# Two bottleneck blocks on one core: start, moments, quad 0's 1x1 and the end in another order

### What is the reference?

```python
# block zero, batch norm (bn) with the statistics of this batch
t = relu(bn(conv1x1(x, w1) + b1, g1, be1))
t = relu(bn(conv3x3(t, w2) + b2, g2, be2))
t = bn(conv1x1(t, w3) + b3, g3, be3)
x = relu(x + softplus(residual_scale)[0] * t)
# block one, no batch norm, scalars for biases
t = conv1x1(x, w1) + bias1b[0]
t = conv3x3(t + bias2a[0], w2) + bias2b[0]
t = conv1x1(t + bias3a[0], w3) + bias3b[0]
x = relu(t * rscale[0] + rbias[0] + x)
```

### What was edited?

It has four parts that share helpers.

**Start.** Unit 0's FP32 tiles are multiplied in the order 1, 0, 3, 2. Unit 1 goes as the later units do, with one FP32 tile and nine fp32r passes; TILED gains 1, and the splits of unit 1 stand first on ScalarE and VectorE. Units 1 and 2 are loaded as four DMAs each, with a semaphore for each tile.

**Moments.** ScalarE normalises its second quad (quad 2) ahead of the first copy of transposes, and its third and fourth after batches 3 and 6; VectorE rectifies its second quad (quad 3) right after the first, and its third after batch 3.

**Quad 0.** conv_a of quad 0 becomes three fp32r passes for each unit and tile. GpSimd makes both halves of y's quad 0 (a0h, a0l) after the low half of the weights. The low halves of block one's 3x3 weights go behind `scale_ready` on GpSimd, and those of conv_d's weights behind quad 3's halves.

**End.** TensorE takes the last quad's products 2 and 3 first, then quad 6's conv_d with product 0 behind its first tile and product 1 behind its last, and then the last quad's conv_d by units: unit 15, four tiles, then unit 14, four tiles. VectorE and ScalarE follow by units. Quad 5 is stored as two units, quad 6 as four tiles, unit 15 as two pairs of tiles, unit 14 as a pair and two single tiles.

```diff
-        TILED = (2, 3, 4, U - 1)
+        TILED = (1, 2, 3, 4, U - 1)
+        def tile_landed(u, c):
+            if u < 3:
+                return (x0_loaded, x1_loaded, x2_loaded)[u][c], 16
+            return landed(u)
...
-            return {... Q - 2: (SZ, SX, SY, SW), Q - 1: (SZ, SX, SY, SW)}.get(q, (SZ,) * CT)[c]
+            return {... Q - 2: (SZ, SX, SZ, SX), Q - 1: (SW, SZ, SX, SY)}.get(q, (SZ,) * CT)[c]
@@ SP
-            for u in range(1, XQ):
-                load_x(u)
+            for u in range(1, 3):
+                for c in range(CT):
+                    sync.dma_start(x[:, u, c, :], x_in[:, u, c, :]).then_inc(tile_landed(u, c)[0], 16)
+            load_x(3)
...
-            for q in range(Q - 2):
+            for q in range(Q - 3):
                 sync.wait_ge(y_ready, 2 * q + 2)
                 sync.dma_start(out[:, 2 * q:2 * q + 2, :, :], x[:, 2 * q:2 * q + 2, :, :]).then_inc(out_stored, 16)
...
+            for u in (U - 6, U - 5):
+                sync.wait_ge(y_ready, u + 1)
+                sync.dma_start(out[:, u, :, :], x[:, u, :, :]).then_inc(out_stored, 16)
+            for c in range(CT):
+                sync.wait_ge(y_ready, U - 4 + c + 1)
+                sync.dma_start(out[:, U - 4:U - 2, c, :], x_quad(Q - 2, c)).then_inc(out_stored, 16)
+            finished = U - 4 + CT
+            for u, tiles in ((U - 1, (0, 2)), (U - 1, (2, 4)), (U - 2, (0, 2)), (U - 2, (2, 3)), (U - 2, (3, 4))):
+                finished += tiles[1] - tiles[0]
+                sync.wait_ge(y_ready, finished)
+                sync.dma_start(out[:, u, tiles[0]:tiles[1], :], x[:, u, tiles[0]:tiles[1], :]).then_inc(out_stored, 16)
@@ GpSimd
             split_low(wc[1][:, :, :], raw3[:, :, :], wc[0][:, :, :]).then_inc(wcl_ready, 1)
+            pool.wait_ge(a2_act, 2)
+            chain(nc.gpsimd.tensor_copy(a0h[:, :, :], pair(y[:, 0, :])))
+            split_low(into_padded(a0l), pair(y[:, 0, :]), a0h[:, :, :]).then_inc(a0_ready, 1)
...
             low_a2(1)
+            pool.wait_ge(scale_ready, 1)
+            nc.gpsimd.tensor_tensor(ul_outer, outer, uh_outer.bitcast(F32), ALU.subtract)
...
@@ ScalarE
+            split_high(1)
             for u in range(2, U):
                 split_high(u)
...
             normalise2_first()
+            normalise2(ACT_RELU[1])
             for i in range(BATCHES):
                 turned_high(i)
-                if i == 0:
-                    normalise2(ACT_RELU[1])
-                if i == 2:
+                if i == 3:
                     normalise2(ACT_RELU[2])
-                if i == 4:
+                if i == 6:
                     normalise2(ACT_RELU[3])
...
+            def finish_unit(i, k):
+                for c in range(CT):
+                    act.wait_ge(sum_ready, CT * (Q - 1 + i) + c + 1)
+                    tile = x[:, U - 2 + k, c, :]
+                    nc.scalar.activation(tile, tile, ACT.Relu, bias=bias_y[:, 0:1]).then_inc(y_ready, 1)
@@ VectorE
             rectify2(0)
+            rectify2(1)
             for i in range(BATCHES):
                 turned_low(i)
-                if i in (1, 4):
-                    rectify2(1 + i // 4)
+                if i == 3:
+                    rectify2(2)
...
+            def t2_unit(i, k):
+                dve.wait_ge(m_done, 4 * (Q - 1) + 3 + i)
+                dve.wait_ge(t2_ready, Q)
+                part = slice(k * N, k * N + N)
+                nc.vector.scalar_tensor_tensor(t2f[:, part], ps[:, slot_m(Q - 1, 1 - k), 0:N], -1.0 if k else 1.0, t2f[:, part],
+                                               ALU.mult, ALU.add).then_inc(unit_ready, 1)
@@ TensorE
-                for c in range(CT if u < 2 else 1):
+                for i, c in enumerate((1, 0, 3, 2) if u == 0 else (0,)):
+                    pe.wait_ge(*tile_landed(u, c))
...
             def conv_a(q, c):
                 if q == 0:
-                    whole(slot_a(q, c), raw3[:, c, :], (y_unit(0), y_unit(1)), True, True).then_inc(a_done, 1)
+                    pe.wait_ge(wcl_ready, 1)
+                    pe.wait_ge(a0_ready, 1)
+                    low = into_padded(a0l)
+                    for k in range(2):
+                        last = three(slot_a(q, c) + k, wc, c, a0h[:, k, :], low[:, k, :], True, True)
+                    last.then_inc(a_done, 1)
                     return
...
-            for k in range(4):
-                conv_m(Q - 1, k)
-            for c in range(CT):
+            conv_m(Q - 1, 2)
+            conv_m(Q - 1, 3)
+            conv_d(Q - 2, 0)
+            conv_m(Q - 1, 0)
+            for c in range(1, CT):
                 conv_d(Q - 2, c)
-            for c in range(CT):
-                conv_d(Q - 1, c)
+            conv_m(Q - 1, 1)
+            for i, k in enumerate((1, 0)):
+                for c in range(CT):
+                    conv_d_unit(i, k, c)
```

More of the change, by code:

```diff
@@ L722, in gather1 @@
                 nc.vector.bn_stats(stats[:, u, :], y_unit(u)).then_inc(stats_done, 1)
+            split_low(1)
             for u in range(2, U):
@@ L1113, in unit1 @@
                     pe.wait_ge(y1_ready, u - XS + 1)
+                for i, c in enumerate((1, 0, 3, 2) if u == 0 else (0,)):
+                    pe.wait_ge(*tile_landed(u, c))
+                    last = nc.tensor.matmul(ps[:, bank, 0:N], raw[:, c, :], x[:, u, c, :], start=i == 0, stop=u == 0 and i == CT - 1)
                 if u > 0:
-                    pe.wait_ge(*landed(u))
-                for c in range(CT if u < 2 else 1):
-                    if u == 0:
-                        pe.wait_ge(x0_loaded[c], 16)
-                    last = nc.tensor.matmul(ps[:, bank, 0:N], raw[:, c, :], x[:, u, c, :], start=c == 0, stop=u < 2 and c == CT - 1)
-                if u >= 2:
                     for c in range(1, CT):
@@ L1134, in _ @@
             unit1(0)
-            unit1(1)
             pe.wait_ge(w1l_ready, 1)
-            for u in range(2, U):
+            for u in range(1, U):
                 unit1(u)
@@ L1334, in conv_d, with conv_d_unit @@
                         pe.wait_ge(sum_ready, CT * q - 1 if c == 0 else CT * q + 1)
[L1335 to L1341 removed]
                 else:
[L1343 removed]
+                    pe.wait_ge(sum_ready, CT * q - 1 + c)
                 high, low = halves_t2(q)
[L1345 to L1350 removed]
+                tile(slot_d(q, c), wd, c, high, low, True, True, (t2l_ready, q + 1)).then_inc(d_done, 1)
+            def conv_d_unit(i, k, c):
+                if c == 0:
+                    pe.wait_ge(unith_ready, i + 1)
+                    pe.wait_ge(unitl_ready, i + 1)
+                if i == 0:
+                    pe.wait_ge(*((t2_ready, Q), (sum_ready, CT * (Q - 2) + 3), (sum_ready, CT * (Q - 2) + 4), (unit_ready, 2))[c])
+                part = slice(k * N, k * N + N)
+                high, low = halves_t2(Q - 1)
+                three(slot_d(Q - 1, c) + k, wd, c, high[:, part], low[:, part], True, True).then_inc(d_done, 1)
             for c in range(CT):
```

131 lines of the change are left out of this document (67 added, 64 removed).

### What did one profiled run look like?

One profiled execution on the slowest core, in us unless ns is written; L12 is line 12 of the kernel. 1 busy time (PEld: TensorE's weight loads), 2 busy tenths in 40 slices (PEclk: granted clock), 3 DMA queues, 4 the chain that ended last, 5 costly groups with the idle time before them and its releaser, 6 DMA issues.

```text
span 280.5 us, 3933 instructions
## 1 busy us (share of the span) xinstructions
PE 269.4 (96%) x1482; PEld 249.7 (89%) x1482; DVE 236.0 (84%) x379; ACT 196.2 (70%) x266; POOL 32.6 (12%) x33
## 2 busy tenths in 40 slices
PE   7999999999999998999999999999999999999990
PEld 3588886999999967978898999999999999999990
DVE  1488897999999768699899799897997997979591
ACT  3477863789768659579795854976958849283683
POOL 0000003000000049826000202002002000000000
PEclk9999999999999999999999999999999999999997
DMA  7999904100000010000000000050050130522287
GB/s 249 417 426 424 419 24 138 63 0 2 0 0 0 2 39 0 2 0 1 2 0 0 2 0 0 4 229 0 2 229 0 68 163 0 231 116 115 86 331 272
DMA packets 6818, 28.44 MB, mean 101 GB/s; under 512 B 912, under 2 KB 3472, under 8 KB 5904
## 3 DMA queue, kind: packets, MB, share of 16 engines
q1 hardware_dynamic: 6512, 27.79, 24.9%
q10 hardware_dynamic: 288, 0.40, 0.4%
HBM read 15.35 MB, written 12.85 MB: 101 GB/s over the span
## 4 chain that ended last, share of the span: by engine, by line
PE 88%; DVE 4%; ACT 3%; DMA 1%; issue 0%; ACTq 0%; SPq 0%; DVEq 0%
PE ps L1161 34%; PE ps L1147 20%; PE ps L1150 10%; PE ps L1128 8%; PE ps L1119 6%; PE ps L1232 4%; ACT x L619 2%; PE ps L1215 2%; PE ps L1209 2%; DMA x<-x_dram 1%; PE ps L1101 1%; DVE x L1002 1%; DVE x L960 1%; ACT at L536 0%; PE ps L1261 0%
## 5 line engine op out<-in xcount | busy, mean ns | idle before, releaser
L574 ACT ACTIVATE x<-x,shift 128x784 f32<-128x784 f32 x32 | 30.1, 948 | 12.7 <-DVE x L960 12.4
L960 DVE SCALAR_TENSOR_TENSOR x<-ps,scale,x 128x784 f32<-128x784 f32 x32 | 32.7, 1031 | 1.0 <-PE ps L1150 0.8
L965 DVE TENSOR_TENSOR xl<-x,xh 128x784 fp32r<-128x784 f32 x28 | 26.9, 996 | 7.8 <-ACT xh L581 7.8
L1161 PE MATMUL ps<-vh,wu0h 128*128 128x364 f32 (+1 forms) x96 | 32.2, 335 | 0.3 <-ACT vh L480 0.3
L1161 PE MATMUL ps<-vh,wu0l 128*128 128x364 f32 (+1 forms) x96 | 32.0, 333 | 0.0
L1161 PE MATMUL ps<-vh,wu1l 128*128 128x364 f32 (+1 forms) x96 | 32.0, 333 | 0.0
L1161 PE MATMUL ps<-vh,wu1h 128*128 128x364 f32 (+1 forms) x96 | 31.9, 333 | 0.0
L1002 DVE SCALAR_TENSOR_TENSOR x<-ps,scal,x 128x784 f32<-128x784 f32 x31 | 31.5, 1029 | 0.0
L1161 PE MATMUL ps<-vl,wu0h 128*128 128x364 f32 (+1 forms) x96 | 30.8, 334 | 0.0
L581 ACT ACTIVATE xh<-x 128x1568 fp32r<-128x1568 f32 x14 | 21.1, 1510 | 2.5 <-PE ps L1150 2.4
L1161 PE MATMUL ps<-vl,wu1h 128*128 128x364 f32 (+1 forms) x96 | 21.6, 333 | 0.0
(11 more groups left out here) (216 smaller groups left out, 703.2 us busy)
## 6 DMA issues: line engine op xcount, KB each, us to landing
x<-x_dram SPq DMA_DIRECT2D x15, 784.0 KB, 7.8
out_dram<-x SPq DMA_DIRECT2D x6, 1568.0 KB, 5.2
out_dram<-x SPq DMA_DIRECT2D x7, 392.0 KB, 3.7
raw<-w_dram SPq DMA_DIRECT2D x1, 1088.0 KB, 5.5
raw<-w_dram SPq DMA_DIRECT2D x1, 576.0 KB, 8.6
raw<-w_dram SPq DMA_DIRECT2D x2, 256.0 KB, 3.1
x<-x_dram ACTq DMA_DIRECT2D x2, 196.0 KB, 3.9
x<-x_dram SPq DMA_DIRECT2D x2, 196.0 KB, 4.2
```

Of the source, the lines that this page charges most:

```text
L574: nc.scalar.activation(x_quad(q, c), x_quad(q, c), ACT.Relu, bias=shift3[:, c:c + 1]).then_inc(x1_ready, 1)
L960: nc.vector.scalar_tensor_tensor(x_quad(q, c), ps[:, bank:bank + 2, 0:N], scale3[:, c:c + 1], x_quad(q, c), ALU.mult, ALU.add).then_inc(s_ ...
L965: nc.vector.tensor_tensor(pair(xl[:, c, :]), x_quad(q, c), pair(xh[:, c, :]).bitcast(F32), ALU.subtract).then_inc(xl_ready, 1)
L1161: return nc.tensor.matmul(by_row(ps[:, bank, 0:N])[:, :, a:RW - b], wu[part][:, TILE[k] + dw, :], by_row(v[:, k, :])[:, :, b:RW - a], star ...
```

### How fast was the old version?

| | us |
|---|---|
| median of 3 runs | 281.67 (281.3 to 282.41) |
| profiled execution | 282.2 |
| span of it in the profile (first to last event) | 280.5 |
| TensorE busy | 269.4 (96%) |
| VectorE busy | 236.0 (84%) |
| ScalarE busy | 196.2 (70%) |
| GpSimd busy | 32.6 (12%) |
| granted TensorE clock, mean | 0.993 |

### What happened to the run time?

Faster: a run takes 1.2% less time than it did.

The changed kernel takes **278.43 us** (median of 4, 278.35 to 278.49); the kernel before took 281.61 beside it (281.3 to 282.41). The ratio is 0.9883, 95% interval 0.9862 to 0.9903: 3.2 less, where 4.6 less was forecast (277.1, range 275.3 to 279.5). Every direction was right and the sum was 1.4 too large. In the pair of profiled executions the difference is larger, 282.2 to 278.35 (spans 280.5 and 276.5), since that execution of before was one of its longer ones.

A forecast was written before the change was run, and what follows sets the result against it. TensorE was taken as the bound, with 88% of the span. Start 1.3, moments 1.0, quad 0 0.9 and end 1.4 sum to 4.6, taking the median 281.67 to 277.1; range 275.3 to 279.5.

The forecast's parts named there:

- which caps the gain near 2.0: Start: with an early clock rise, TensorE runs into unit 5's low halves, ready at 18.70, limiting the gain to about 2.0.
- the missing stand: Start: TensorE's 0.86 stand before its first tile disappears, so the clock may rise before 10.21; start term taken as 1.3.
- the place named as the tightest, quad 7: Moments stage: least slack at quad 7, put at 112.1 on ScalarE, with its transposes at 112.3 on TensorE.
- 0.28 more of loose time up to 116.83: Moments stage: besides the 0.98 before 107.74, another 0.28 of TensorE's time up to the stage's end may go.
- TensorE doesn't wait for the first sum behind the scale: Quad 0's last 1x1: TensorE needs VectorE's first sum at 122.3 and comes at 122.9, so no wait.
- the room before the next sum covers the second: Block one's first low halves: slack before VectorE's next sum hides the second being slowed by GpSimd; both slow costs 0.7 more.
- Rival (2): GpSimd's traffic cuts quad 0's term to 0.2 and the moments stage gives 0.5: 278.3; chance 0.10.
- the rule cited there: Shared SBUF interfaces: GpSimd collides with VectorE instructions reading two SBUF inputs, slowing both first low halves; quad 0's term 0.2.
- the move of the weight differences behind the scale: GpSimd's subtractions, 1.9 each, run from 121.3 to about 131, hidden because block one's first 3x3 comes some 20 behind the scale.
- The backlog: End: fewer output stores queue behind the last Relu, last bytes near 277.2 instead of 278.56; span ends 1.4 earlier.
- (3): The start gives nothing because loads with short rows land late: 278.4; chance 0.06.
- Rival (5): Slower: TensorE, idle for unit 1's splits, keeps 1.2 GHz; held until 24, the kernel takes 284; chance 0.03.

The follow-up runs named there:

- w_late: Changed kernel with the load of the 3x3's weights issued behind unit 11 of x instead of unit 9; 277.69 us.
- u_start: Changed kernel with the start of the kernel before (unit 0's tiles in order, unit 1 as four FP32 tiles, units 1 and 2 loaded whole); 278.64 us.
- tiled: Changed kernel with the 3x3's weights loaded behind unit 11 and units 5, 6, 7, 12, 13, 14 also split tile by tile; 276.91 us.
- m1_early: tiled with the last quad's product 1 behind quad 6's second tile instead of its fourth, VectorE's and ScalarE's work for the last unit moved along; 276.98 us.
- warm13: Kernel before with 13 warming matmuls instead of 10; 281.0 us, ratio 0.9999.
- halfwarm: Kernel before with each warming matmul of 392 columns cut into two of 196; 280.45 us, ratio 0.9959.
- u_quad0: Changed kernel with conv_a of quad 0 back in FP32 and GpSimd's order of before; 279.13 us.
- w_ahead: Changed kernel with GpSimd's low halves of the 3x3's weights right behind quad 1's low half, and conv_d's ahead of quad 3's halves; 279.89 us.
- u_end: Changed kernel with the end of before (products 0 to 3, quad 6, quad 7 whole, quad 5 stored whole); 279.42 us.
- a_start: Kernel before with the new start alone; 281.64 us, ratio 1.0015.

### Why was the prediction right, and where it was too large?

**Start (1.3 taken; 0.88 in the pair of profiles, 0.2 in the median).** The first matmul came at 4.57 as forecast, the clock rose before 10.2, and the low half of unit 5 was a cap, at 1.84 left of 2.33 gained up to there. The step that failed is "which caps the gain near 2.0": I had taken that landing for the only one in the way. Unit 10 is the next: it landed at 27.9 instead of 27.0 and cost 0.56 more. The 3x3's weights stand ahead of it in both kernels (w_late, which moves them behind unit 11, ends the first 1x1 0.61 earlier), so they do not make the difference. The profiles show a load of instructions there, which begins at 24.96 in the changed kernel and at 26.93 in before. DMA queues of the changed kernel between 24 and 26, and of before between 26 and 28:

```profile
q8 instruction: 1, 0.02, 3.4%
```

```profile
q8 instruction: 1, 0.02, 3.2%
```

In before and u_start it comes behind unit 10's landing or just ahead of it, and unit 11 is late instead (2.6 to 2.7 behind unit 10 where the others follow by 1.9); in the nine other profiles with the weights behind unit 9 it comes at 23.9 to 25.2, and unit 10 lands at 27.8 to 28.2. No run moved this load by itself.

Another 0.39 goes in the chain from the first 1x1's end to the 3x3 (4.83 for 4.44). Most of it is one place, VectorE's step L801 in the changed kernel (in before, L759, it takes 0.22 and nothing stands idle ahead of it):

```profile
45.63 0.31 DVE L801 SCALAR_TENSOR_TENSOR gr<-r,std,half_g 128x1 f32<-128x1 f32 x1 [0.26 <-DVE r L799]
```

The idle 0.26 stands in all eight profiles with the new start and its five units by tiles, and neither in the four with the old start nor in tiled and m1_early; its cause is open.

I also took one execution for the kernel. Before's executions differ by up to 2, its profile has the late rise, and where the old start's clock rises early (warm13, halfwarm) the new start gains nothing by the end of the first 1x1 and starts the 3x3 0.3 later, so the median gain is far below that of a pair. My reason for the early rise, the missing stand, is not borne out.

**Moments (1.0 taken; 0.72 and 0.8).** TensorE begins the first moments where I put them and the rectified quad is not waited for. The end came 10.1 behind the start, not 9.6. Of the time lost 0.1 is at the place named as the tightest, quad 7: ScalarE's copies stand in a row there, and one cycle of TensorE takes 1.02 where the others take 0.91 (111.56 to 112.58). 0.11 more is in the last thirteen moments (2.05 for 1.94). The other 0.3 is the term "0.28 more of loose time up to 116.83": a cycle of four moments and four transposes takes 0.91 in both kernels, so there was none to gain. Mis-sized within its ends.

**Quad 0 (0.9 taken; 0.60 and 0.7).** The passes saved 0.97, as worked out. Two steps failed in part, and TensorE waited twice for sums, by about 0.18 each. The first wait, at 125.67, comes ahead of any low half. I had checked that TensorE doesn't wait for the first sum behind the scale; it waits for the sixth. VectorE's nine sums in the changed kernel:

```profile
119.72 8.57 DVE L1003 SCALAR_TENSOR_TENSOR x<-ps,scale,x 128x784 f32<-128x784 f32 x9
```

They follow each other without a gap, 0.95 apart, from the scale on, and the sixth ends near 125.5. The second wait, at 143.82, answers to "the room before the next sum covers the second": both first low halves met GpSimd (3.51 for 2.57) and VectorE's lead was used up. In u_quad0 the two take 2.57 again, and neither wait is there:

```profile
128.96 2.57 DVE L1003 TENSOR_TENSOR xl<-x,xh 128x784 fp32r<-128x784 f32 x2
```

Rival (2)'s mechanism was at work at a quarter of its price (0.18 of 0.7), and the trace agrees with the rule cited there as far as both being slow. What I had put down as free, the move of the weight differences behind the scale, is what makes the part pay: without it 1.5 is lost (w_ahead), and the whole part is worth 0.7.

**End (1.4 taken; 1.8 in the pair, 1.0 in the median).** The backlog was the gain, as forecast, and the last Relu was none: relative to TensorE's first product of the last quad it comes 0.15 later, not 0.2 earlier, since quad 6's fourth tile waited for the bank of its second, until VectorE had added that one (263.43 to 264.47; TensorE's tile at 264.52 took 0.98 for 0.72). TensorE's last product so ends 10.79 behind its first, for the 10.5 of the forecast; from there to the last Relu it took the 6.3 forecast. Beside u_end the whole gain is in the tail, 2.8 for 3.9. The pair's other 0.8 comes from no step of mine: the load of instructions that fell among the old stores (halfwarm). It is also large enough to explain why the parts undone one by one add up to 2.7 and not to 3.2: with the old end in the new kernel that load comes ahead of the stores. The start's added instructions left it among them (a_start, 269.0); with quad 0's passes besides, the one other difference in TensorE's program between a_start and u_end, it comes at 261.5.

**Sum.** Three terms came between their ends and the start's below its own, and all four were taken larger than what undoing them costs. That the total still lies in the range is in part luck: the profile of before, against which I summed, held a late rise of the clock and a load of instructions among its stores, and neither was in my sum. The nearest of the rivals is (3), the start that gives nothing: its 278.4 is the time that was measured, but short rows are not why; the loads came as close together as before up to the weights (the small ones 0.5 apart, unit 2 landed at 10.30 for 10.40, unit 5 at 16.0 for 16.1). Rival (5), the clock held low, shows in no profile.

### What carries over to other kernels?

A stage that is made faster runs into the next limit inside the same stage: list for every later unit when its data lands, not for the first one alone, and move unrelated loads (here the 3x3's weights, 0.7) behind the ones that become urgent. Work that is moved "off the path" to GpSimd must be held against every VectorE instruction beside it, the smallest too, since here either waited for the whole of the other. Before a gain at the end of a kernel is credited to an order, compare the places of the instruction loads in the two profiles, and repeat executions where a start varies.

### What did the hardware show that was not expected?

- An instruction of VectorE on 128 x 4 elements took 1.76 instead of 0.17 beside a GpSimd subtraction, and ended with it.
- A load of instructions of 16 KB on one of 16 DMA engines, among stores without a gap, made the tile stores land 0.8 to 0.9 later; it was moved by changing nothing but the number of TensorE's instructions.
- The place at which the first matmuls go from 1.2 to 2.4 GHz differed between executions with the same first tiles and a like stand ahead of them (before 5.2 in one, 9.9 in another), while the granted clock read 1.00 throughout.
